# A graph-attention and mixture-of-experts kernel: operand buffers at multiples of 512 bytes, spare rows written in the loop, all down weights split first

**Profile.** The page is one execution under the profiler, slowest core; times in us unless marked ns, Lnnn a source line. Parts: engine busy times, 40 slices in busy tenths (PEclk is TensorE's granted clock), DMA queues, the critical chain, the costliest instruction groups (busy, mean ns, idle before and its releaser), DMA issues.

```text
span 962.3 us, 21141 instructions
## 1 busy us (share of the span) xinstructions
PE 888.5 (92%) x6224; PEld 819.5 (85%) x6225; DVE 661.6 (69%) x1473; ACT 501.4 (52%) x830; POOL 472.3 (49%) x441
## 2 busy tenths in 40 slices
PE   5589999998999999999968999999999999999993
PEld 3468888887888888888858999999999999999993
DVE  5676777876677887676668966666666666666661
ACT  1445545553545555554325556656666555656651
POOL 3115544445544445445438975455555444455553
PEclk9779999998999999999989999999999999999997
DMA  8222732233232231112285465555544555554533
GB/s 291 62 74 73 280 106 87 99 117 95 83 105 86 96 96 68 56 65 85 85 235 172 74 106 91 90 89 89 86 86 86 82 82 88 89 89 83 92 53 39
DMA packets 79334, 96.39 MB, mean 100 GB/s; under 512 B 15280, under 2 KB 70832, under 8 KB 79152
## 3 DMA queue, kind: packets, MB, share of 16 engines
q1 hardware_dynamic: 52688, 59.74, 21.4%
q0 software_dynamic: 26592, 36.00, 20.5%
HBM read 48.63 MB, written 47.07 MB: 99 GB/s over the span
## 4 chain that ended last, share of the span: by engine, by line
PE 72%; DVE 13%; issue 6%; ACT 4%; DMA 2%; SPq 1%; POOL 1%; DVEq 0%; POOLq 0%; ACTq 0%
PE ps_H L1426 20%; PE ps_Y L1448 19%; PE ps_G L644 9%; PE ps_U L644 7%; PE ps_R L613 4%; PE ps_X L1437 3%; PE ps_E L700 3%; DVE relu_x L913 2%; PE ps_D L677 1%; DVE x L923 1%; DMA out_rows<-y_sb,rows 1%; DVE hidT L944 1%; PE ps_R L636 1%; ACT L488 1%; ACT hidT_h L495 1%
## 5 line engine op out<-in xcount | busy, mean ns | idle before, releaser
L1287 POOL DMA_INDIRECT out_rows<-y_sb,rows x142 | 226.2, 1593 | 196.9 <-DVE y_sb L1398 148.0
L1325 ACT ACTIVATE hid<-ps_H 128x512 f32<-128x512 f32 x142 | 84.9, 598 | 174.2 <-PE ps_H L1426 174.2
L405 POOL DMA_INDIRECT regions<-xn,scatter_row x128 | 129.6, 1012 | 87.5 <-DVEq L45 43.9
L1365 DVE TENSOR_TENSOR hT_lo<-hid,hT_hi 128x512 fp32r<-128x512 f32 x142 | 107.9, 760 | 88.2 <-ACT hT_hi L1334 88.2
L1448 PE MATMUL ps_Y<-w_hi,hT_hi 128*128 x568 | 166.2, 293 | 1.9 <-DVE y_sb L1398 1.8
L1426 PE MATMUL ps_H<-xT_hi,up_hi 128*128 128x256 f32 x568 | 162.3, 286 | 3.5 <-DVE xT_lo L1383 3.5
L1426 PE MATMUL ps_H<-xT_hi,up_lo 128*128 128x256 f32 x568 | 161.8, 285 | 0.0
L1426 PE MATMUL ps_H<-xT_lo,up_hi 128*128 128x256 f32 x568 | 161.8, 285 | 0.0
L1448 PE MATMUL ps_Y<-w_lo,hT_hi 128*128 x568 | 160.6, 283 | 0.0
L1448 PE MATMUL ps_Y<-w_hi,hT_lo 128*128 x568 | 160.4, 282 | 0.0
L1426 PEld LDWEIGHTS ps_H<-xT_hi,up_hi 128*128 128x128 f32 x568 | 110.1, 194 | 4.2 <-DVE xT_lo L1383 4.2
(11 more groups left out here) (193 smaller groups left out, 2060.6 us busy)
## 6 DMA issues: line engine op xcount, KB each, us to landing
rows<-regions SPq DMA_DIRECT2D x71, 265.0 KB
xT_sb<-in_x_cols SPq DMA_DIRECT2D x16, 512.0 KB
x_sb<-in_x SPq DMA_DIRECT2D x16, 512.0 KB
out_rows<-x SPq DMA_DIRECT2D x16, 512.0 KB
up_raw<-in_experts SPq DMA_DIRECT2D x8, 512.0 KB, 8.7
w_lo<-in_experts SPq DMA_DIRECT2D x7, 512.0 KB, 7.9
regions<-zero_rows SPq DMA_DIRECT2D x9, 265.0 KB, 4.5
out_rows<-y_sb,rows POOLq DMA_INDIRECT x142, 4.1
```

Of the source, the lines that this page charges most:

```text
L405: pool.indirect_dma_start(out=regions, out_offset=bass.IndirectOffsetOnAxis(ap=scatter_row[:, par, c:c + 1], axis=0), in_=xn2[:, slot, c % ...
L1287: pool.indirect_dma_start(out=out, out_offset=bass.IndirectOffsetOnAxis(ap=rows[:, slot, t, D + E:DX].bitcast(U32), axis=0), in_=y_sb[:, s ...
L1325: act.activation(hid[:, ks], ps_H[:, ks], ACT.Silu).then_inc(S["silu_ready"], 1)
L1365: dve.tensor_tensor(hT_lo[:, par, ks], hid[:, ks], hT_hi[:, par, ks].bitcast(F32), ALU.subtract).then_inc(S["hlo_ready"], 1)
```

**Starting point.**

| what | value |
|---|---|
| median of three runs | 964.42 us |
| the profiled execution: its own time | 964.09 us |
| the profiled execution: its span | 962.3 us |
| TensorE matmul busy | 888.5 us (92%) |
| VectorE busy | 661.6 us (69%) |
| ScalarE busy | 501.4 us (52%) |
| GpSimd busy | 472.3 us (49%) |

**Task.**

```python
x = x + gnn(layernorm(x), adj, W, a)        # Wh = h @ W; masked softmax over 64 neighbours; elu(att @ Wh)
xf = layernorm(x)                           # [8192, 256]
logits = xf @ gate_w.T                      # [8192, 8]
topk_w, idx = top_k(logits, 2); topk_w = softmax(topk_w)
h = silu(xf @ w1[e].T)                      # 256 -> 512, per expert
routed = sum_e comb[:, e] * (h @ w2[e].T)   # 512 -> 256
shared = silu(xf @ sg_gate.T) * (xf @ sg_up.T) @ sg_down.T
x = x + routed + shared
```

**Change tried.** The buffers are put in another order, with fill between them, so that those that TensorE reads start at multiples of 512 bytes; a few small ones now share memory with others. The two spare blocks whose address is fixed are written in the fourth round of the first stage and no longer between the stages. GpSimd splits all eight down weights before its first add.

```diff
+        keep("head", [P, 96])
         w_first = keep("w_first", [P, WC])
...
-        tile_row = keep("tile_row", [P, NB], I32)
...
+        tile_row = keep("tile_row", [P, P], I32)
...
+    WP = D + D // 2
...
+        wh = sb("wh", [P, 2, GT, WX])
+        sb("gap_a", [P, 112])
+        w_ext = sb("w_ext", [P, KD, WP])
         same_graph = sb("same_graph", [P, P])
+        before_f = sb("before_f", [P, P])
+        ones_f = sb("ones_f", [P, P])
+        exp_z = sb("exp_z", [P, 2, 2 * D])
+        relu_x = sb("relu_x", [P, 2, 2 * D])
+        xn2T = sb("xn2T", [P, KD, TG])
...
+        s_hi = sb("s_hi", [P, 3, WC], F32R)
+        s_lo = sb("s_lo", [P, 3, WC], F32R)
+        xT_h = sb("xT_h", [P, 2, KD, TG], F32R)
+        xT_l = sb("xT_l", [P, 2, KD, TG], F32R)
...
+        a_rows = gate[:].rearrange("p b c -> p (b c)")[:, 0:2 * D].rearrange("p (s f) -> p s f", s=2)
+
+        fresh, tab = (t[:].rearrange("p h c -> p (h c)")[:, 600:600 + 4 * NB].rearrange("p (n j) -> p n j", n=4) for t in (exp_z, relu_x))
...
                 if isinstance(i, int) and i == 3:
 
+                    sp.wait_ge(S["a_const"], 1)
+                    sp.dma_start(regions[E * REG:E * REG + BT, :].rearrange("(t p) d -> p t d", p=P), zero_rows[:]).then_inc(S["padded"], 16)
+                    sp.dma_start(out[T:T + BT, :].rearrange("(t p) d -> p t d", p=P), zero_rows[:, :, 0:D]).then_inc(S["padded"], 16)
...
-                    sp.dma_start(regions[E * REG:E * REG + BT, :].rearrange("(t p) d -> p t d", p=P), zero_rows[:]).then_inc(S["padded"], 16)
-                    sp.dma_start(out[T:T + BT, :].rearrange("(t p) d -> p t d", p=P), zero_rows[:, :, 0:D]).then_inc(S["padded"], 16)
...
         rows = sb("rows", [P, 8, BP, DX])
+        sb("gap", [P, 112])
         up_hi = sb("up_hi", [P, 2, WC], F32R)
...
             def body(j, slot):
-                if isinstance(j, int) and 0 <= j + 2 < E - 2:
-                    split_down(j + 2)
...
-            split_down(0)
+            for e in range(E):
+                split_down(e)
             for par in range(2):
                 pool.wait_ge(stored[par], through(NG - 2 + par, par, 16))
             for j in range(-1, 4):
                 body(j, j % 8)
-            for e in range(6, E):
-                split_down(e)
```

More of the change, by code:

```diff
@@ L100, in gat_moe @@
         ident = keep("ident", [P, P])
-        tile_row = keep("tile_row", [P, NB], I32)
-        tile_exp = keep("tile_exp", [P, NB], I32)
-        tile_num = keep("tile_num", [P, NB], I32)
-        add_after = keep("add_after", [P, NB], I32)
+        tile_row = keep("tile_row", [P, P], I32)
+        tile_exp = keep("tile_exp", [P, P], I32)
+        tile_num = keep("tile_num", [P, P], I32)
+        add_after = keep("add_after", [P, P], I32)
         x2 = keep("x2", [P, 4, GT, D])
@@ L142, in part_a @@
         adj_sb = sb("adj_sb", [P, 2, GT, N], I32)
-        wh = sb("wh", [P, 2, GT, WX])
-        w_ext = sb("w_ext", [P, KD, WX])
-        a_rows = sb("a_rows", [P, 2, D])
         ej_diag = sb("ej_diag", [P, GT, N])
@@ L153, in part_a @@
         probsT = sb("probsT", [P, GT, P])
+        wh = sb("wh", [P, 2, GT, WX])
+        sb("gap_a", [P, 112])
+        w_ext = sb("w_ext", [P, KD, WP])
         same_graph = sb("same_graph", [P, P])
+        before_f = sb("before_f", [P, P])
[3 more added lines that the diff above has]
+        xn2T = sb("xn2T", [P, KD, TG])
+        gt = sb("gt", [P, GT, E, E])
+        ge = sb("ge", [P, GT, E, E])
+        s_hi = sb("s_hi", [P, 3, WC], F32R)
+        s_lo = sb("s_lo", [P, 3, WC], F32R)
+        xT_h = sb("xT_h", [P, 2, KD, TG], F32R)
+        xT_l = sb("xT_l", [P, 2, KD, TG], F32R)
+        gate = sb("gate", [P, 2, TG])
+        hidT = sb("hidT", [P, 2, TG])
+        hidT_h = sb("hidT_h", [P, KH, TG], F32R)
+        hidT_l = sb("hidT_l", [P, KH, TG], F32R)
         node_of = sb("node_of", [P, N])
-        before_f = sb("before_f", [P, P])
         before = sb("before", [P, P], BF16)
@@ L167, in part_a @@
         landed = sb("landed", [P, NB])
-        fresh = sb("fresh", [P, 4, NB])
         jrow_row = sb("jrow_row", [P, NB])
@@ L174, in part_a @@
         gw = sb("gw", [P, KD, E])
-        ones_f = sb("ones_f", [P, P])
         stats1 = sb("stats1", [P, GT, 6])
@@ L186, in part_a @@
         prod2 = sb("prod2", [P, GT])
-        wa_tmp = leaky[:].rearrange("p t j -> p (t j)")
-        centred = masked
         row_max = sb("row_max", [P, GT])
@@ L191, in part_a @@
         row_inv = sb("row_inv", [P, GT])
-        exp_z = sb("exp_z", [P, 2, 2 * D])
-        relu_x = sb("relu_x", [P, 2, 2 * D])
         xn2 = sb("xn2", [P, 4, GT, DX])
@@ L200, in part_a @@
         top_inv = sb("top_inv", [P, GT])
-        xn2T = sb("xn2T", [P, KD, TG])
-        gt = sb("gt", [P, GT, E, E])
-        ge = sb("ge", [P, GT, E, E])
         rank = sb("rank", [P, GT, E])
@@ L218, in part_a @@
         offset_step = sb("offset_step", [P, E])
[L219 to L226, removed]
         pad_row = sb("pad_row", [P, E], I32)
+        wa_tmp = leaky[:].rearrange("p t j -> p (t j)")
+        centred = masked
+        a_rows = gate[:].rearrange("p b c -> p (b c)")[:, 0:2 * D].rearrange("p (s f) -> p s f", s=2)
+        fresh, tab = (t[:].rearrange("p h c -> p (h c)")[:, 600:600 + 4 * NB].rearrange("p (n j) -> p n j", n=4) for t in (exp_z, relu_x))
         big = [exp_z[:].rearrange("p h c -> p (h c)")[:, 0:NB * E], relu_x[:].rearrange("p h c -> p (h c)")[:, 0:NB * E]]
-        tab = sb("tab", [P, 4, NB])
         ps_R = [psum(f"ps_R{n}", [P, 512]) for n in range(2)]
@@ L289, in _ @@
             sp.dma_start(w_ext[:, :, 0:D], W.rearrange("(k p) f -> p k f", p=P)).then_inc(S["a_win"], 16)
-            sp.dma_start(a_rows[:], a.rearrange("(o s f) u -> o s (f u)", o=1, s=2).to_broadcast([P, 2, D])).then_inc(S["a_rows_in"], 16)
+            sp.dma_start(a_rows, a.rearrange("(o s f) u -> o s (f u)", o=1, s=2).to_broadcast([P, 2, D])).then_inc(S["a_rows_in"], 16)
             for g in range(2):
@@ L474, in keep_wh @@
                     wait_if(act, S["z_ready"], (X - 1) * 2)
-                act.activation(wh[:, par, t], wh_bank(X, t)[:, 0:WX], ACT.Identity, scale=rstd1[:, par, t:t + 1]).then_inc(S["wh_copied"], 1)
+                act.activation(wh[:, par, t, 0:WX], wh_bank(X, t)[:, 0:WX], ACT.Identity, scale=rstd1[:, par, t:t + 1]).then_inc(S["wh_copied"], 1)
             def keep_xn2T(Q, par, k):
@@ L612, in wh_tile @@
                 for k in range(KD):
-                    last = pe.matmul(wh_bank(X, t)[:, 0:WX], xT_sb[:, par, k, t * P:(t + 1) * P], w_ext[:, k],
+                    last = pe.matmul(wh_bank(X, t)[:, 0:WX], xT_sb[:, par, k, t * P:(t + 1) * P], w_ext[:, k, 0:WX],
                                      start=(k == 0), stop=(k == KD - 1))
@@ L1030, in block_tables @@
                     do(dve.scalar_tensor_tensor(out=tab[:, 3], in0=tab[:, 0], scalar=-float(E * REG), in1=tab[:, 2], op0=ALU.add, op1=ALU.mult))
-                    do(dve.tensor_scalar(tile_row[:], tab[:, 3], float(E * REG), None, ALU.add))
-                    do(dve.tensor_scalar(tile_exp[:], tab[:, 1], -1.0, float(WC), ALU.add, ALU.mult))
-                    do(dve.tensor_copy(tile_num[:], tab[:, 1]))
+                    do(dve.tensor_scalar(tile_row[:, 0:NB], tab[:, 3], float(E * REG), None, ALU.add))
+                    do(dve.tensor_scalar(tile_exp[:, 0:NB], tab[:, 1], -1.0, float(WC), ALU.add, ALU.mult))
+                    do(dve.tensor_copy(tile_num[:, 0:NB], tab[:, 1]))
                 else:
@@ L1040, in block_tables @@
                     do(dve.scalar_tensor_tensor(out=fresh[:, 0], in0=fresh[:, 3], scalar=2.0 * ADD_INC, in1=landed[:], op0=ALU.mult, op1=ALU.add))
-                    do(dve.tensor_scalar(add_after[:], fresh[:, 0], -2.0 * ADD_INC, None, ALU.add))
+                    do(dve.tensor_scalar(add_after[:, 0:NB], fresh[:, 0], -2.0 * ADD_INC, None, ALU.add))
             def fill(i, par, slot):
```

**After the run.** Change in run time: +0.58%.

| what | before | after |
|---|---|---|
| median time, six runs each | 964.83 us | 970.53 us |
| ratio to before, 95% interval | | 1.0058 [1.0042, 1.0073] |
| span of the profiled execution | 962.3 us | 969.4 us |
| TensorE matmul busy | 888.5 us | 890.4 us |

The change makes the kernel slower by 0.6%, 5.7 us by the medians; the two profiled spans are 7.1 us apart. The work is the same, so the question is where TensorE stood still or ran slower.

What follows compares the result with a forecast made beforehand. TensorE was taken to bound almost the whole kernel. With matmul spacing likely staying at 120 ns, 5.7 us from an earlier down product, counted as 6 with slower splits, gave 964.4 - 6 = 958.4: predicted 958 us, range 908 to 966.

Steps and rivals of the forecast that it cites:

- The first add moves to about 534: On GpSimd in the expert stage: four splits of about 4.3 us now precede the first add, moving it from 520.53.
- TensorE enters the fourth down product near 540, where it started at 545.68: In the expert stage: the first add's y buffer lets TensorE into this product earlier, a gain of 5.7 us.
- The sum: Fourth down product near 540 against 545.68: 5.7 us gained, counted as 6 us with slower splits under contention.
- Two fewer spare blocks bring the row loads 2.7 us earlier: Between the stages: SyncE issues one spare block per 1.35 us; two fewer bring forward row loads that TensorE awaits.
- I give removal 4 chances in 10: Expert-stage matmuls each lose 11 to 13 ns, 37 to 44 us in all; shared expert could add 10 to 15.
- the sum behind 915 us: 71 tiles x 48 matmuls x 11 to 13 ns, plus possibly 10 to 15 us from the shared expert, partly lost elsewhere.
- The way to be slower that was named: Back-to-back splits slow VectorE's subtractions, hold adds past 545 and stall TensorE longer; kernel ends at 969 us; slower 0.10.

**Why the prediction was wrong.**

The main cause of the slowdown is the order of the splits: eight splits of down weights in a row on GpSimd push its first add from 520.5 to 537.1 us. VectorE waits for GpSimd's signal before it empties the product buffer, so TensorE idles 3.73 us and starts its fourth down product 4.3 us late; then the next adds wait for landings that no split fills any more, and the fifth product is 7.1 us late. With the old order put back alone the changed kernel took 964.66 us (0.9989 [0.9973, 1.0004] of before), and the new order alone in the old kernel took 972.22 us (1.0067 [1.0045, 1.0089]).

- **"The first add moves to about 534": nearly right.** It came at 537.1. The 2.7 us that the passage between the stages was to give did not come, and the four added splits took 4.6 us each in place of 4.3.
- **"TensorE enters the fourth down product near 540, where it started at 545.68": the step that failed.** The row at 545.68 is the sixth down product. The fourth started at 532.55 before the change, without a wait; after it, at 536.87. The sum set a new time of one tile against an old time of another and read a loss of 4.3 us as a gain of 5.7. With the right tile the same estimate says slower by some 7 us. Its 540 was itself 3 us too late: VectorE is released when GpSimd's sequencer has passed the adds, 1.2 us before the first add's record begins.
- **The landing waits were left out.** Before, splits stood between the first tiles' adds, so GpSimd split weights while adds landed. With all splits ahead it idles 3.02 and 3.32 us there, and these waits bring the delay from 4.3 us at the fourth product to 7.1 at the fifth. With them taken away the kernel took 969.74 us (1.0042 [1.0024, 1.0059]); that interval overlaps the changed kernel's (1.0058 [1.0042, 1.0073]), so by the times their share is not shown. The trace shows the sixth product 1.8 us earlier. With six splits ahead and two after the third tile's adds it took 970.1 us (1.0051 [1.0033, 1.0068]): the first wait was gone and came back at the seventh product, 4.75 us long, because the fourth tile's adds stood behind two splits and both landing waits.
- **The clock after an idle TensorE was not priced, and in the changed kernel it hardly counts.** After the 3.73 us the matmuls start 213 ns apart, at a granted clock of 0.50, until 542.7; the product took 5.28 in place of 2.95 us. But the fifth product then had to wait for GpSimd anyway. With the new order alone in the old kernel the fourth product kept a granted clock of 1.00 after an idle time of 3.56 us, and the fifth still started 9.06 us behind it, against 8.96 in the changed kernel.
- **"Two fewer spare blocks bring the row loads 2.7 us earlier": wrong in size.** The spacing of 1.35 us was read from the blocks whose address is loaded from a table; about half of it (0.65 us) is that load (line 331). The two blocks with a fixed address have none and were issued 0.56 us apart. The last block was issued at 489.90 before and at 489.27 after, its landing took 5.30 in place of 4.84 us, and the first row load's address was read at 494.85 in place of 495.02: 0.2 us gained.
- **"I give removal 4 chances in 10", ending near 915 us: it did not come.** Before and after, TensorE issues 2524 and 2522 matmuls in the same 300 us, at a granted clock of 1.00. Starts at multiples of 512 bytes gain nothing that the runs show for the fp32r operands of this kernel: with them and the old order of the splits it took 0.9989 [0.9973, 1.0004] of before. No run shows the 11 to 13 ns per matmul that the sum behind 915 us takes off, nor its 10 to 15 us for the shared expert; both were the author's estimates. What the traces show is 120 ns from start to start at a granted clock of 1.00 in both layouts, and 213 ns at 0.50.
- **The way to be slower that was named (slower subtractions on VectorE hold the adds past 545, TensorE stalls, 969 us)** came near the time, but only half by its mechanism. Adds were held back and TensorE stalled. What held the first add was the length of four more splits, though: VectorE had ended its subtraction and was idle 2.49 us, waiting for GpSimd's signal, before it freed TensorE. That 969 is so near 970.5 is in part luck.

VectorE's subtraction does take longer beside GpSimd's splits. In the trace before, one and the same VectorE subtraction (line 1371) takes 1.22 us at 501.86, where GpSimd has no instruction, and 3.42 us at 541.63, beside two splits. Both kernels have such subtractions of 3.42 us, however, and the one ahead of the new wait ended 2.49 us before VectorE was released, so they don't make the difference.

**What to carry to other kernels.**

When a helper engine does both preparation and the hand-off that lets other engines go on, its preparation can fill the waits of the hand-off for nothing; put in one block ahead, it delays the first hand-off by about the length of what was moved (here 16.6 us, for four splits of 4.6 us), and the waits stay (3.02 and 3.32 us). Work out for each tile when it must be released, and compare the same tile before and after: count the products in the chain, since their rows all look alike. Look at what the wait counts, too: here the third tile waits for adds although a y buffer is free for it. No run tried a looser count for the first tiles. When two delays end at the same product, ask of each whether the product would have started earlier without it; only the one that ends last costs time. Read the price of a DMA issue from an issue of the same kind: with a loaded address it was 1.35 us here, with a fixed one 0.56.

**What the runs showed of the hardware.**

- A TensorE stall of 3 to 4 us did not always cost the clock. After 3.73 us idle 24 matmuls of 256 columns started 213 ns apart (granted 0.50); after 3.56 us, with the new order alone in the old kernel, they kept 120 ns (granted 1.00), and the clock fell one product later, after 2.62 us more (granted 0.51). What decides between the two stays open. With six splits ahead the stall of 4.75 us was followed by 24 matmuls in 4.97 us, and the next down product came 8.04 us behind in place of 6.18: 1.9 us by the clock.
- At a granted clock of 0.50 fp32r matmuls of 256 columns start 213 ns apart (before, 501 to 506 us; after, 537 to 542.6 us); at 1.00 they start 120 ns apart, in the old layout and in the new. 120 is 13 ns more than half of 213; why, no run shows.
- GpSimd's sequencer ran ahead of the records of its engine: in the trace after the change VectorE was released at 535.9 by a signal that stands behind both adds of the first tile in the program, and their records begin at 537.13 and 539.44.
